# Output products one pair later, PSUM banks of their own for the last pairs, GpSimd's last subtractions in halves behind the routing

### What does this kernel compute?

```python
def _L0_attn_ref(x, wq_a, q_a_ln_w, wq_b, wkv_a, kv_a_ln_w, wkv_b, wo):   # 16 heads, causal, S = 1024
    ...
    scores = (einsum('bhsc,btc->bhst', q_abs, kv) + einsum('bhsd,bxtd->bhst', q_pe, k_pe)) * SCALE
    attn = softmax(where(causal, scores, finfo.min))
    x = einsum('bhst,btc->bhsc', attn, kv)            # values, in the 64 wide latent
    x = einsum('bhsc,hdc->bhsd', x, out_absorb)
    return x.transpose(0, 2, 1, 3).reshape(b, s, NH * VH) @ wo.T

def _L0_ffn_ref(x, gate_kernel, wi_0, wi_1, wo):      # 8 experts, D = M = 256, all computed densely
    top_k_weights, top_k_indices = top_k(x @ gate_kernel, 2)
    combine_w = sum(one_hot(top_k_indices, E) * softmax(top_k_weights)[..., None], axis=-2)
    h0, h1 = einsum('bsd,edm->bsem', x, wi_0), einsum('bsd,edm->bsem', x, wi_1)
    return einsum('bsem,emd->bsd', silu(h0) * h1 * combine_w[..., None], wo)

sa, ca, ga, sb, cb, gb = (silu(c) @ wmod).reshape(6, 256)
ga, gb = (sign(g) * maximum(abs(g), 0.25) for g in (ga, gb))
h = layernorm(x) * (1 + ca) + sa
x = x + ga * _L0_attn_ref(h, ...)
h = layernorm(x) * (1 + cb) + sb
x = x + gb * _L0_ffn_ref(h, ...)
```

### What was edited?

The turned results of pairs 5, 6 and 7 get a bank each, and the values of pair 7 get one as well; the values of pair 6 wait only for the division of pair 5. On TensorE the output product of a pair comes one pair later, and the turning of pair 6 behind the values of pair 7. On ScalarE and VectorE the copies of pair 5's and 6's turned results move behind the work of the next pair, and VectorE's divisions of pairs 6 and 7 stand together. The modulation's columns are made 128 wide (each column of the factor repeated) in place of one wide; three of the four come between the last output product and the layer norm, with two warming products in place of four behind them. ScalarE's upper part of expert 7 moves behind the copy of `gb`. GpSimd's lower parts of experts 5 and 6 are cut in halves; the halves of 6 and all of 7 stand behind the lower part of `h2`, and, all but the first half of 6, behind the end of the routing (`comb_done`), ahead of the work on `gb`.

```diff
...
@@ -216,6 +216,7 @@
         ABS_BANKS = ((6, 1), (5, 6))
         WARM_BANK, FRONT_BANK, REST_BANK = 6, 4, 3
         MODB_BANK = 2
+        LAST_ACC, LAST_TURNS = 3, (2, 4, 7)
         V2_BANKS, GA_BANK, GB_BANK = (4, 5, 5, 5), 4, 0
         ACC_BANK, OUT_BANK = 4, 5
         H2_BANKS, LG_BANK = (1, 6), 7
@@ -232,14 +233,14 @@
         def sbk(slot):
             return ps[:, 2 + slot, :]
 
-        def xacc():
-            return ps[:, ACC_BANK, 0:2 * VC].rearrange("p (b c) -> p b c", b=2)
-
-        def xturn():
-            return ps[:, ACC_BANK, P + BLK:2 * P + BLK]
-
-        def turned_part(b, h):
-            return xturn()[KVL * b:KVL * (b + 1), BLK * h:BLK * (h + 1)]
+        def xacc(p):
+            return ps[:, LAST_ACC if p == NP - 1 else ACC_BANK, 0:2 * VC].rearrange("p (b c) -> p b c", b=2)
+
+        def xturn(p):
+            return ps[:, LAST_TURNS[p - NP + 3] if p >= NP - 3 else ACC_BANK, P + BLK:2 * P + BLK]
+
+        def turned_part(p, b, h):
+            return xturn(p)[KVL * b:KVL * (b + 1), BLK * h:BLK * (h + 1)]
 
         def tbank(p, k):
             return T_BANKS[(3 * p + k) % 2]
@@ -412,8 +413,8 @@
 
             def take_att(p):
                 act.wait_ge(av_mm, p + 1)
-                act.activation(att_t[0:KVL, p, 0], turned_part(0, 0), ACT.Copy)
-                act.activation(att_t[KVL:P, p, 0], turned_part(0, 1), ACT.Copy).then_inc(xt_act, 1)
+                act.activation(att_t[0:KVL, p, 0], turned_part(p, 0, 0), ACT.Copy)
+                act.activation(att_t[KVL:P, p, 0], turned_part(p, 0, 1), ACT.Copy).then_inc(xt_act, 1)
 
             def upper(e):
                 act.wait_ge(v2_mm, 4)
@@ -452,24 +453,27 @@
                 take_first(p)
                 if p < 2:
                     take_v2(2 + p)
-                if p >= 1:
+                if 1 <= p < NP - 2:
                     take_att(p - 1)
                 if p + 1 < NP:
                     exps(p + 1)
+                if p == NP - 1:
+                    take_att(p - 2)
                 for e in uppers[p]:
                     upper(e)
                 if p in (0, 2):
                     own_part(p // 2 + 2)
 
+            take_att(NP - 2)
+            take_att(NP - 1)
             act.wait_ge(table_done, 2)
             act.activation(table_s[:], ident[:, 0:1], ACT.Silu).then_inc(table_done, 1)
-            take_att(NP - 1)
             upper(E - 2)
-            upper(E - 1)
-
-            act.wait_ge(modb_mm, 3)
-            act.activation(mod_b[:, 0:2], ps[:, MODB_BANK, 0:2], ACT.Copy).then_inc(mod_done, 1)
-            act.activation(mod_b[:, 2:4], ps[:, MODB_BANK, 2:4], ACT.Copy, bias=1.0).then_inc(mod_done, 1)
+
+            act.wait_ge(modb_mm, 2)
+            second = ps[:, MODB_BANK, :].rearrange("p (n j) -> p n j", j=P)
+            act.activation(mod_b[:, 0:2], second[:, 0:2, 0], ACT.Copy).then_inc(mod_done, 1)
+            act.activation(mod_b[:, 2:4], second[:, 2:4, 0], ACT.Copy, bias=1.0).then_inc(mod_done, 1)
             act.wait_ge(mod_done, 3)
             act.wait_ge(h2_mm, 1)
             act.activation(h2_hi[:, 1, :], ps[:, H2_BANKS[1], 0:P], ACT.Identity, scale=mod_b[:, 3:4],
@@ -479,6 +483,7 @@
 
             act.wait_ge(gb_mm, 1)
             act.activation(gb[:], ps[:, GB_BANK, 0:HID], ACT.Copy).then_inc(gb_done, 1)
+            upper(E - 1)
 
             def silu(e):
                 act.wait_ge(h_mm, e + 1)
@@ -668,12 +673,12 @@
 
             def take_att(p):
                 dve.wait_ge(av_mm, p + 1)
-                dve.tensor_copy(att_t[0:KVL, p, 1], turned_part(1, 0))
-                dve.tensor_copy(att_t[KVL:P, p, 1], turned_part(1, 1)).then_inc(xt_dve, 1)
+                dve.tensor_copy(att_t[0:KVL, p, 1], turned_part(p, 1, 0))
+                dve.tensor_copy(att_t[KVL:P, p, 1], turned_part(p, 1, 1)).then_inc(xt_dve, 1)
 
             def divide(p):
                 dve.wait_ge(pv_mm, p + 1)
-                x = xacc()
+                x = xacc(p)
                 dve.reciprocal(rden[:, p, :], x[:, :, KVL]).then_inc(rden_done, 1)
                 dve.wait_ge(rden_done, p + 1)
                 dve.tensor_tensor(xn[:, p], x[:, :, 0:KVL], rden[:, p, :].unsqueeze(2).to_broadcast([P, 2, KVL]),
@@ -701,11 +706,9 @@
             max_first(1)
             max_rest(1)
             for p in range(NP):
-                if p >= NP - 2:
-                    take_att(p - 1)
                 take_own(p)
                 take_last(p)
-                if 1 <= p < NP - 2:
+                if 1 <= p < NP - 1:
                     take_att(p - 1)
                 if p + 2 < NP:
                     max_first(p + 2)
@@ -714,9 +717,13 @@
                     dve.wait_ge(v2_mm, 4)
                     dve.wait_ge(ld_exp[HI_DVE], 16)
                     dve.tensor_copy(w_hi[:, HI_DVE], w_exp[HI_DVE].rearrange("p k w m -> p (k w m)")).then_inc(hi_dve, 1)
-                divide(p)
+                if p < NP - 2:
+                    divide(p)
                 if p in (0, 2):
                     choose_queries(p // 2 + 2)
+            divide(NP - 2)
+            divide(NP - 1)
+            take_att(NP - 2)
             take_att(NP - 1)
 
 
@@ -872,11 +879,11 @@
                 pool.tensor_tensor(g[:], g[:], gsign[:], ALU.mult).then_inc(step, 1)
                 pool.wait_ge(step, 5)
 
-            def lower(e):
+            def lower(e, ks=slice(0, KH)):
                 parts = slice(0, 3 if e < GATED else 2)
                 pool.wait_ge(*upper_made(e))
-                pool.tensor_tensor(w_parts[e][1][:, :, parts], w_exp[e][:, :, parts], w_parts[e][0][:, :, parts].bitcast(F32),
-                                   ALU.subtract).then_inc(lo_done, 1)
+                return pool.tensor_tensor(w_parts[e][1][:, ks, parts], w_exp[e][:, ks, parts],
+                                          w_parts[e][0][:, ks, parts].bitcast(F32), ALU.subtract)
 
             pool.wait_ge(ga_done, 1)
             bounded(ga, ga_step)
@@ -885,15 +892,19 @@
             lower_queries(2)
             gate_v2(3)
             lower_queries(3)
-            for e in range(GATED):
-                lower(e)
+            for e in range(GATED - 1):
+                lower(e).then_inc(lo_done, 1)
+            lower(GATED - 1, slice(0, 1)).then_inc(lo_half, 1)
             second_factor()
             pool.wait_ge(xn2_done, 1)
-            for e in range(GATED, E):
-                lower(e)
-
+            lower(GATED - 1, slice(1, KH)).then_inc(lo_done, 1)
+            pool.wait_ge(h2lo_done, 1)
+            lower(GATED, slice(0, 1)).then_inc(lo_half, 1)
             pool.wait_ge(route, 7)
             pool.tensor_tensor(rs[:, 5:6], euler[:], rs[:, 4:5], ALU.pow).then_inc(rexp, 1)
+            pool.wait_ge(comb_done, 1)
+            lower(GATED, slice(1, KH)).then_inc(lo_done, 1)
+            lower(GATED + 1).then_inc(lo_done, 1)
             pool.wait_ge(gb_done, 1)
             bounded(gb, gb_step)
             for e in range(GATED, E):
@@ -916,30 +927,23 @@
                                    stop=(k == KH - 1))
                 return mm
 
-            def columns(bank, wmod, first, ns):
-                for n in ns:
-                    for k in range(KH):
-                        mm = pe.matmul(ps[:, bank, n:n + 1], wmod[:, k, first + n * P:first + (n + 1) * P], csil[:, k:k + 1],
-                                       start=(k == 0), stop=(k == KH - 1))
-                return mm
-
             def keep_warm(n, bank=WARM_BANK):
                 for _ in range(n):
                     pe.matmul(ps[:, bank, 0:P], warm_mat[:], warm_mat[:], start=True, stop=True)
 
             pe.wait_ge(set_done, 1)
-            def spread_columns(bank, first):
-                for n in range(KH):
+            def spread_columns(bank, wmod, first, ns):
+                for n in ns:
                     for k in range(KH):
-                        mm = pe.matmul(ps[:, bank, n * P:(n + 1) * P], wmod_a[:, k, first + n * P:first + (n + 1) * P],
+                        mm = pe.matmul(ps[:, bank, n * P:(n + 1) * P], wmod[:, k, first + n * P:first + (n + 1) * P],
                                        csil[:, k:k + 1].to_broadcast([P, P]), start=(k == 0), stop=(k == KH - 1))
                 return mm
 
             keep_warm(15)
             pe.wait_ge(csil_done, 1)
             pe.wait_ge(ld["mod_a"], 16)
-            spread_columns(CA_BANK, HID).then_inc(mod_mm, 1)
-            spread_columns(SA_BANK, 0).then_inc(mod_mm, 1)
+            spread_columns(CA_BANK, wmod_a, HID, range(KH)).then_inc(mod_mm, 1)
+            spread_columns(SA_BANK, wmod_a, 0, range(KH)).then_inc(mod_mm, 1)
 
             def fold_queries(g):
                 pe.wait_ge(ld[f"wqn{g}"], 16)
@@ -1073,7 +1077,7 @@
                 modulation(GA_BANK, wmod_b[:, :, 0:HID]).then_inc(ga_mm, 1)
 
             def second_columns(ns):
-                columns(MODB_BANK, wmod_b, 2 * HID, ns).then_inc(modb_mm, 1)
```

(32 more changed lines are left out.)

### What does the profiler show before the change?

How to read it: one execution, slowest core, us unless ns; L and a number is a source line. 1 busy time by engine, 2 the same in 40 slices (tenths; PEclk the granted TensorE clock), 3 DMA queues, 4 the chain that set the end, 5 groups by cost and what they waited for, 6 DMA issues and landing times.

```text
span 108.5 us, 2465 instructions; the slowest of 8 cores (107.1 to 108.5 us)
## 1 busy us (share of the span) xinstructions
PE 101.9 (94%) x894; PEld 85.5 (79%) x894; DVE 74.8 (69%) x218; ACT 66.6 (61%) x169; POOL 60.9 (56%) x54
## 2 busy tenths in 40 slices
PE   6999999699999999999999999999899999999990
PEld 6997799427968868777898898897688777788990
DVE  0015797689787878699789979778834698534471
ACT  3107376604596768799997978989698411345430
POOL 0001035667800399977380094949799897996420
PEclk9999999999999999999999999999999999999999
DMA  2889999999999999999300000000000000000001
GB/s 24 235 219 292 312 301 269 288 356 293 305 282 343 333 300 360 335 350 319 163 29 0 0 0 6 0 3 0 0 6 0 3 0 0 6 3 0 0 0 48
DMA packets 4316, 15.69 MB, mean 145 GB/s; under 512 B 592, under 2 KB 1360, under 8 KB 4048
## 3 DMA queue, kind: packets, MB, share of 16 engines
q1 hardware_dynamic: 4016, 15.44, 45.7%
q10 hardware_dynamic: 288, 0.10, 0.6%
HBM read 15.40 MB, written 0.13 MB: 143 GB/s over the span
## 4 chain that ended last, share of the span: by engine, by line
PE 64%; DMA 15%; DVE 9%; SPq 5%; issue 2%; POOL 1%; ACT 1%; DVEq 0%; ACTq 0%
DMA rope_s<-in_rope 15%; PE ps L1099 7%; PE ps L1170 5%; PE ps L1296 5%; PE ps L1274 5%; PE ps L1164 5%; PE ps L1117 4%; PE ps L1132 4%; PE ps L1055 4%; PE ps L1142 3%; PE ps L1196 3%; PE ps L1186 2%; PE ps L1283 2%; PE ps L915 2%; DVE w_hi L716 2%
## 5 line engine op out<-in xcount | busy, mean ns | idle before, releaser
L878 POOL TENSOR_TENSOR lo_first<-w_first,w_hi 128x1536 fp32r<-128x1536 f32 x4 | 13.8, 3458 | 10.6 <-ACT w_hi L422 10.6
L800 POOL TENSOR_TENSOR rstd<-var_e,half_neg 128x4 f32<-128x4 f32 (+1 forms) x3 | 2.6, 868 | 15.0 <-DVE var_e L540 15.0
L401 ACT ACTIVATE probs<-ps,neg_use 128x128 f32<-128x128 f32 x32 | 9.1, 368 | 1.1 <-DVE neg_use L657 1.0
L928 PE MATMUL ps<-warm_mat 128*128 128x128 f32 x42 | 8.0, 369 | 1.0 <-DVE k_tok L510 1.0
L493 ACT ACTIVATE act_hi<-ps 128x256 fp32r<-128x256 f32 x8 | 3.1, 385 | 8.9 <-PE ps L1283 8.9
L928 PEld LDWEIGHTS ps<-warm_mat 128*128 128x128 f32 x42 | 7.6, 280 | 1.0 <-DVE k_tok L510 1.0
L1164 PEld LDWEIGHTS ps<-v_either,probs_t 128*128 128x128 f32 x48 | 6.3, 189 | 2.2 <-issue 1.1
L774 DVE TENSOR_TENSOR act_lo<-ps,act_hi 128x256 fp32r<-128x256 f32 x8 | 3.4, 425 | 6.2 <-ACT act_hi L493 5.8
L1164 PE MATMUL ps<-v_either,probs_t 128*128 128x130 f32 x48 | 6.9, 279 | 0.5 <-DVE q_all L672 0.4
L1170 PE MATMUL ps<-k_tok,probs_t 128*64 128x65 f32 x192 | 7.4, 226 | 0.0
L1170 PEld LDWEIGHTS ps<-k_tok,probs_t 128*64 128x64 f32 x192 | 6.2, 137 | 1.0
(11 more groups left out here) (222 smaller groups left out, 302.6 us busy)
## 6 DMA issues: line engine op xcount, KB each, us to landing
w_first<-in_w_exp SPq DMA_DIRECT2D x4, 768.0 KB, 23.2
wo<-in_wo SPq DMA_DIRECT2D x2, 1024.0 KB, 21.3
wqn<-in_wqn SPq DMA_DIRECT2D x2, 768.0 KB, 15.6
wqn<-in_w_exp SPq DMA_DIRECT2D x2, 768.0 KB, 26.8
x_tok<-in_xk SPq DMA_DIRECT2D x2, 512.0 KB, 9.2
wmod_b<-in_wmod_b SPq DMA_DIRECT2D x1, 768.0 KB, 24.0
x_t<-in_w_exp SPq DMA_DIRECT2D x1, 768.0 KB, 26.5
x_tok<-in_w_exp SPq DMA_DIRECT2D x1, 768.0 KB, 28.6
```

Of the source, the lines that this page charges most:

```text
L401: act.activation(probs[:, p % 2, u * P:(u + 1) * P], sx(p % 2)[:, u * P:(u + 1) * P], ACT.Exp, bias=bias[:, u:u + 1]).then_inc(exp_x, 1)
L878: pool.tensor_tensor(w_parts[e][1][:, :, parts], w_exp[e][:, :, parts], w_parts[e][0][:, :, parts].bitcast(F32), ALU.subtract).then_inc(lo ...
L928: pe.matmul(ps[:, bank, 0:P], warm_mat[:], warm_mat[:], start=True, stop=True)
```

### How fast was the old version?

| | us |
|---|---|
| median of 3 runs | 110.52 (110.5 to 110.67) |
| the profiled execution, its own time | 110.31 |
| span of the profiled core (slowest of 8, 107.1 to 108.5) | 108.5 |
| PE busy | 101.9 (94%) |
| VectorE / ScalarE / GpSimd busy | 74.8 / 66.6 / 60.9 |

### What was expected?

Two waits were taken as the bound: the shared accumulator around the last pairs, and VectorE behind GpSimd. 1.8 - 0.2 + 0.6 gave 2.2 us earlier, less 0.7 lost: -1.5 us, so 109.0 us, range 108.3 to 110.0.

### Did it help?

New time over old: 0.9894, so faster.

| | before | after |
|---|---|---|
| median of 4 runs, us | 110.59 (lowest 110.5) | 109.56 (lowest 109.06) |
| the profiled execution, its own time | 110.31 | 109.62 |
| span of its slowest core | 108.5 (core 2) | 107.8 (core 4) |

The ratio to the kernel before is 0.9894, 95% interval 0.9866 to 0.9923, so the kernel is faster. The medians lie 1.0 us apart and the ratio is worth 1.17 us: one of the four runs after (111.71) fell in the chip's slower state, and it counts in the median but not in the ratio. The new time lies inside the range that was forecast, 0.56 us above the forecast itself.

What follows compares the result with a forecast made beforehand.

Steps and rivals of the forecast that it cites:

- First step: Attention's end: pair 7's values no longer wait for the shared accumulator, exponentials about 0.5 us earlier; last output product 1.8 us earlier.
- Second step: TensorE's filler before the layer norm: wider modulation columns take longer than the norm needs, giving back about 0.2 us.
- Third step: Layer norm and routing: halved subtractions free `h_lo` about 0.5 us sooner, routing ends about 3 us earlier; TensorE gains 0.6.
- Fourth step: Experts' outputs: work on `gb` stands behind 3.7 us of subtractions, ScalarE's queue waits for the gated product; 0.7 us lost.
- The strongest way to the other side: Routing: a half still blocks VectorE, gate chain slips 3.7 us, ScalarE holds experts 3 and 4 for 2.5 us; 111.0 us.

### Why the prediction came out right in direction and 0.3 to 0.5 us too large in size

The kernel went from 110.59 to 109.56 us (ratio 0.9894, interval 0.9866 to 0.9923); 109.0 was forecast, in a range of 108.3 to 110.0. Places are given in us behind the start of TensorE's turning of pair 6's probabilities, a mark that the change leaves alone; they are medians of eight cores, which agree within about 0.1 us. Where two places of one trace are compared with each other, they are its own times, 72.62 at the mark in the changed kernel. An expert's turning is TensorE's transposing of its activations; experts are numbered from 0, so that the fifth turning is expert 4's, and the last product is that of expert 7's output.

**The main cause.** Two waits end together, and neither alone gives the gain. Pair 7's values no longer wait for the accumulator of pair 6: the last output product ends at 8.66 in place of 10.15. And GpSimd's long subtractions no longer stand ahead of, or beside, VectorE's and its own small operations of the layer norm and the routing: the first expert's turning comes at 18.34 in place of 20.48. With the new banks and orders but GpSimd as before, the last product ends at 33.70 (33.72 before): GpSimd's whole subtraction of expert 5, 3.43 us, held the layer norm's factor, which then starts at 11.36 in place of 10.07. With GpSimd's part alone it ends at 34.03, later than before. Together 32.54. The prediction had no term for the norm's factor: it let the gain at the output product pass on to the layer norm, and this came true only because the change also halves expert 5's subtraction.

**First step, the last output product 1.8 us earlier: right in mechanism, 1.5 us in size.** The prediction had ScalarE's exponentials 0.5 us earlier; pair 7's came 0.63 us earlier (1.19 in place of 1.82), but they did not set its turning, which in both kernels follows TensorE's own work on pair 6 without a wait and came 0.45 us earlier with it. With the values of pair 7 put back into the shared bank, they start at 6.01 in place of 4.67 and the product ends at 10.08, so without the bank the gain is gone. How much the bank gives alone is open, since VectorE's division of pair 6, which the values then wait for, also comes later in the new order (it ends at 5.87 in place of 4.93 before). The 0.3 us too much: the chain of waits of the changed kernel holds only TensorE's own work between pair 7's turning and the last output product, 5.4 us without a gap, among it the output product that now stands ahead of the values (0.43) and the modulation column ahead of the last two (0.46). That work stands where the waits were, and with no gap left there nothing that another engine does sooner could bring the product earlier.

**Second step, 0.2 us lost to the modulation's columns made 128 wide: not seen.** The layer norm's turning on TensorE stayed 2.49 us behind the last output product (2.48 before). TensorE's filler there, 1.34 + 0.87 + 0.45 us by the chain, just fits: in the changed kernel's trace the normed tokens are ready at 83.71 and their turning starts at 83.77.

**Third step, `h_lo` 0.5 us and the routing 3 us earlier, of which TensorE takes 0.6: right.** `h_lo` ends 0.55 us earlier against the layer norm, the routing 2.9 us earlier in all, the first turning gains 0.66 on top of the 1.48. What `h_lo` gained did not reach the routing, whose first reduction starts 2.68 us behind the layer norm's turning before and after, now held by TensorE's logits: the 2.9 us are 1.48 from the first step and 1.44 from the routing itself, where one operation fell from 1.61 to 0.23 us. The reading behind it, that small VectorE operations wait for GpSimd's, is shown by the kernel with the last two subtractions whole and ahead of the routing again: a `tensor_scalar` of 8 columns took 1.07 us (0.23 in the changed kernel), a `tensor_tensor` of one column 1.93 (0.16), the latter ending at 90.56 in that kernel's trace, where GpSimd's subtraction ends at 90.54, and the first turning came at 20.22. The Trainium skill, SBUF — State Buffer, section Who interferes with whom, says that a VectorE instruction with two SBUF inputs contends with a GpSimd instruction that reads SBUF, that one in a two-port mode contends with GpSimd too, and that one with at most one SBUF input outside these modes, as a reduction, does not; of two that contend, the one issued first holds the other back for its whole length. This trace agrees for the `tensor_tensor` (1.93 us), for the reduction between the two stopped operations (0.16) and for an operation with its second input in PSUM (0.17); in which mode the `tensor_scalar` ran no trace here shows.

**Fourth step, 0.7 us given back through the gate `gb`: right in mechanism, 1.03 us in size.** 3.66 us of subtractions now stand ahead of the work on `gb`, the first gated weights come about 1.9 us later (1.7 forecast), ScalarE stands still for 3.40 us with their split at the head of its queue, and TensorE waits for the copies behind it. The 0.7 was an estimate without a working. Up to the sixth expert's turning 0.68 us are indeed lost, but ScalarE stays behind for the copies of experts 4 and 5 too, and 0.3 more are lost up to the seventh. Without GpSimd's five operations on `gb` (4.7 us, that part of the computation left out) the end comes at 31.50 in place of 32.54, with everything up to the fifth expert's turning unmoved; from there to the end 4.63 us pass, and 4.62 before the change. Moving ScalarE's two splits two experts later gives 0.37 us of it (32.17, ratio 0.9846 to the kernel before); there expert 7's output product waits 0.30 us for GpSimd's last lower part.

**The sum.** Measured 1.49 - 0.01 + 0.66 + 0.07 on the way to the fifth expert, less 1.03, is 1.18 us in this stretch, against 1.5 forecast. The ratio of the times is worth 1.17 us, the medians differ by 1.03. That the first expert's turning came 2.14 us earlier where 2.2 was forecast is partly luck: the first step was put 0.31 us too high, and the 0.19 us too much that was deducted for the second hid most of it. What is left of the miss is the fourth step, 0.33 us.

**The strongest way to the other side**, a routing that hardly gains because one of the halves still blocks VectorE, did not come: of the first half of expert 6 (1.28 us, 85.97 to 87.25) VectorE's `tensor_scalar` at 87.11 met only the end, and took 0.23, as long as another of 8 columns at 89.37 with GpSimd idle.

### What carries over to other kernels?

When a wait is taken away, look at once for the next queue that the earlier data meet: here 1.49 us reached the layer norm only because a 3.4 us instruction of GpSimd was cut in two ahead of it. Work moved off a critical chain can come to stand ahead of something else in the same queue; follow that to the end, through every engine whose queue holds an instruction waiting for it, and not only to the first late copy. To compare two traces of an eight-core program, take a mark that the change leaves alone: differences of 0.3 us that the times left open were the same on eight cores to about 0.1.

### What was not expected of the hardware?

VectorE's rounding of the weights of expert 4 to their upper part (128x1536, fp32 from SBUF to SBUF) ended at the same place in both kernels, though it starts 0.11 us earlier against the mark in the changed one. Timeline of the kernel after:

```profile
72.89 3.45 POOL L885 TENSOR_TENSOR lo_first<-w_first,w_hi 128x1536 fp32r<-128x1536 f32 x1 [1.44 <-ACT w_hi L423]
...
75.17 1.99 DVE L719 CAST w_hi<-x_t 128x1536 fp32r<-128x1536 f32 x1
```

It ends at 77.16, which is 0.82 us behind the end of GpSimd's subtraction at 76.34; before it took 1.87 us from 74.79 and ended at 76.66, 0.82 us behind the end of that subtraction at 75.84. That reads as a cast of 0.82 us that waited for GpSimd, as the small operations did. No run took the subtraction away from beside it, so this stays a reading of two traces.
